# Who prepares the row numbers, who turns first, and how far ahead the dense layers run, in a graph-network kernel

**Profiler page.** The page is one execution under the profiler, slowest core; times in us unless marked ns, Lnnn a source line. Parts: engine busy times, 40 slices in busy tenths (PEclk is TensorE's granted clock), DMA queues, the critical chain, the costliest instruction groups (busy, mean ns, idle before and its releaser), DMA issues.

```text
span 10286.0 us, 192442 instructions
## 1 busy us (share of the span) xinstructions
PE 6689.8 (65%) x46640; PEld 5862.4 (57%) x46640; DVE 6391.9 (62%) x14391; ACT 3616.4 (35%) x10119; POOL 5091.2 (49%) x4833
## 2 busy tenths in 40 slices
PE   7899999900079997555566655566537666556665
PEld 6688889800079997554445554456524555445555
DVE  8899994300066665554776656666568666666656
ACT  0133330000067875333671116811149311671111
POOL 0047778877734445773017750077600577117750
PEclk9999999999999999886898877988769888898876
DMA  9987775566589998776697775977819877997770
GB/s 386 388 243 184 185 185 126 124 158 161 145 265 322 327 322 248 192 191 114 234 358 220 215 156 198 374 213 217 182 48 393 272 218 210 290 357 216 211 164 13
DMA packets 1567390, 2320.64 MB, mean 226 GB/s; under 512 B 974516, under 2 KB 1046056, under 8 KB 1567320
## 3 DMA queue, kind: packets, MB, share of 16 engines
q1 hardware_dynamic: 1227608, 1356.73, 39.1%
q0 software_dynamic: 292608, 911.36, 32.7%
q10 hardware_dynamic: 47104, 51.75, 2.3%
HBM read 1328.55 MB, written 986.78 MB: 225 GB/s over the span
## 4 chain that ended last, share of the span: by engine, by line
POOL 29%; issue 22%; DMA 17%; PE 16%; DVE 7%; ACT 7%; ACTq 2%; DVEq 1%; POOLq 0%; SPq 0%
POOL by_src L588 16%; DMA ring<-gathered,gidx 8%; POOL ring L659 8%; PE ps L767 6%; POOL ring L643 4%; DMA rows<-by_src,gidx 3%; ACT ring L1085 3%; PE ps L845 3%; ACT hring L1095 3%; DMA gathered<-ring 2%; DMA frows<-by_src 2%; PE ps L760 2%; PE ps L683 1%; PE ps L868 1%; DMA bc<-tidrow 1%
## 5 line engine op out<-in xcount | busy, mean ns | idle before, releaser
L659 POOL DMA_INDIRECT ring<-gathered,gidx x2176 | 2314.1, 1063 | 2871.5 <-DMA gathered<-ring 2126.4
L588 POOL DMA_INDIRECT by_src<-prow,ppos x1562 | 1713.0, 1097 | 1113.1 <-DMA ppos<-pos 637.4
L997 ACT COPY gidx<-move 128x4 int32 (+1 forms) x816 | 158.7, 199 | 3713.5 <-DMA ring<-gathered,gidx 2396.7
L1389 DVE TENSOR_REDUCE red<-ps 128x256 f32<-128x768 f32 x680 | 650.0, 956 | 1167.1 <-PE ps L845 944.1
L1468 DVE CAST ring<-ps 128x384 bf16<-128x384 f32 x2176 | 1140.5, 553 | 317.1 <-PE ps L760 247.1
L760 PE MATMUL ps<-hring,oht_g 128*128 128x192 bf16 x8704 | 963.3, 246 | 527.3 <-ACT ring L1085 132.0
L1085 ACT CAST ring<-ps 128x384 bf16<-128x384 f32 x2176 | 1138.0, 525 | 10.4 <-PE ps L760 10.2
L760 PEld LDWEIGHTS ps<-hring,oht_g 128*128 128x128 fp8e4 x8704 | 655.3, 97 | 835.2 <-issue 810.5
L767 PE MATMUL ps<-frows,hring 128*128 128x193 f32 x4352 | 1019.1, 387 | 167.6 <-DMA frows<-by_src 121.8
L728 PE MATMUL ps<-snap,oht_e 98*128 98x98 f32 x3130 | 1056.9, 441 | 0.0
L767 PEld LDWEIGHTS ps<-frows,hring 128*128 128x128 f32 x4352 | 889.8, 234 | 188.0 <-issue 90.7
(11 more groups left out here) (226 smaller groups left out, 12918.8 us busy)
## 6 DMA issues: line engine op xcount, KB each, us to landing
gathered<-ring SPq DMA_DIRECT2D x544, 768.0 KB
by_src<-zeros SPq DMA_DIRECT2D x34, 6272.0 KB, 46.1
frows<-by_src SPq DMA_DIRECT2D x544, 392.0 KB
oht_g<-oht SPq DMA_DIRECT2D x544, 256.0 KB, 5.0
gathered<-got SPq DMA_DIRECT2D x136, 776.0 KB
prow<-in_edge_attr_n SPq DMA_DIRECT2D x284, 352.0 KB
bc<-tidrow ACTq DMA_DIRECT2D x313, 160.0 KB
prow<-in_edge_attr SPq DMA_DIRECT2D x142, 352.0 KB
```

The source lines that it names most:

```text
L588: pool.indirect_dma_start(out=table, out_offset=bass.IndirectOffsetOnAxis(ap=ppos[:, s, j:j + 1], axis=0), in_=prow[:, s, j, :], in_offset ...
L659: pool.indirect_dma_start(out=ring[:, c, :], out_offset=None, in_=gb, in_offset=offsets(g, c % 4)).then_inc(q.got[c], 16)
L1389: return dve.tensor_reduce(red[:, u, :, 0:D], sums_of(bank)[:, :, 0:HW].rearrange("p b (a d) -> p b d a", d=D), AX.X, ALU.add)
```

**Old kernel.**

- median of 3 runs: 10284.52 us (10280.11 to 10292.66)
- the profiled execution: 10287.77 us, span 10286.0 us
- busy: PE 65%, DVE 62%, PE weight loads 57%, GpSimd (POOL) 49%, ACT 35%
- chain that ended last, by engine: POOL 29%, issue 22%, DMA 17%, PE 16%, DVE 7%, ACT 7%
- pass by dst begins, by the chain: 2880 us
- first and last gather of the four sums start at: 5354.6 and 9982.4 us

**Task.**

```python
def _demo_layer(h, src, dst, deg_pos, inv_deg, Wg, Wl, Ws, b):          # three times
    g = h @ Wg
    neigh_mean = segment_sum(h[dst], src, num_segments=n) * inv_deg[:, None]
    extra = neigh_mean @ Wl + h @ Ws
    return elu(g + deg_pos[:, None] * extra + b)
...
x = layernorm(x + L0(x))
# L1: both directions of every edge and one self-loop for each node
seg_sum = segment_sum(concat([x[node_i], stf], 1), node_i)
source_node_vec = seg_sum / max(cnt, 1)
target_vec = concat([x[node_j], ef, et], 1)
neighbors_sum = relu(segment_sum(target_vec @ W1.T + b1, node_i))
x = layernorm(x + concat([neighbors_sum, source_node_vec], 1) @ W2.T + b2)
```

**Modification.** In the pass by src and in the sums GpSimd copies the four row numbers of a group itself and waits for its own copy before the group's gathers; ScalarE's copies there go. In the pass by dst ScalarE still copies them. The feature sums of the `sums` rotate over four banks instead of two. In the pass by dst TensorE turns block b+1 before the feature sum of block b, one semaphore stands for turn, sum and pick, and VectorE reads the picked rows after its own add. In the dense layers the fronts run two groups ahead and TensorE multiplies group i before it turns group i+2; in the last layer the first half of `finish` is put ahead of the next front.

```diff
+            def row_numbers(q, j, g, count):
+                pool.tensor_copy(gidx[:, g, :], gb_row[q.k][:, bass.ds(4 * j, 4)]).then_inc(q.idx, 1)
+                pool.wait_ge(q.idx, count)
+                pool.nop(nofuse=True)
...
                         if c % 4 == 0:
-                            pool.wait_ge(q.idx, 4 * i + (q.q0 + g + 1))
                             if not first:
                                 pool.wait_ge(q.mm, 4 * i + (q.f0 + g - 3))
                             pool.nop(nofuse=True)
+                            row_numbers(q, 4 * i + g, g, 4 * i + (q.q0 + g + 1))
                         pool.indirect_dma_start(out=ring[:, c, :], out_offset=None, in_=gb,
...
             def wide_by_dst(q):                                   # TensorE
-                def body(i, first):
+                def body(i, first, last=False):
                     for c in range(TURN):
                         b, u = TURN * i + c, c % 2
-                        pe.wait_ge(q.oh, b + 1)
-                        if not first or c > 1:
-                            pe.wait_ge(q.oht, b - 1)
-                        turned(q, b, u, 2 + u, oh[:, c % 4])
+                        if not (last and c == TURN - 1):
+                            pe.wait_ge(q.oh, b + 2)
+                            if not first or c > 0:
+                                pe.wait_ge(q.oht, b)
+                            turned(3 - u, oh[:, (c + 1) % 4])
                         pe.wait_ge(q.ohf, b + 1)
...
-                        feature_sum(u, ohf[:, u], rows[:, c % 8]).then_inc(q.mm, 1)
+                        feature_sum(u, ohf[:, u], rows[:, c % 8])
...
-                        pick(4 + 2 * u, oht[:, c % 8, :], hring[:, c % 8, :]).then_inc(q.gmm, 1)
-                loop(pe, body)
+                        pick(4 + 2 * u, oht[:, c % 8, :], hring[:, c % 8, :]).then_inc(q.mm, 1)
+                pe.wait_ge(q.oh, 1)
+                turned(2, oh[:, 0]).then_inc(q.tr, 1)
...
-                        if q.f0 > 0 or not first or g > 1:
-                            pe.wait_ge(feat_add, f - 1)
-                        feature_sum(4 + u, fohf, frows[:, u]).then_inc(feat_mm, 1)
+                        if q.f0 > 0 or not first or g > 3:
+                            pe.wait_ge(feat_add, f - 3)
+                        feature_sum(4 + g, fohf, frows[:, u]).then_inc(feat_mm, 1)
...
-                turn(0, 0)                                        # TensorE, dense layers
-                with pe.Fori(0, NGROUPS // 2 - 1) as half:
+                for u in range(2):
+                    turn(u, u)
+                for u in range(2):
+                    product(u, u, u)
+                    turn(2 + u, u)
+                with pe.Fori(1, NGROUPS // 2 - 1) as half:
                     for u in range(2):
-                        turn(2 * half + (u + 1), 1 - u)
                         product(2 * half + u, u)
...
+                        turn(2 * half + (u + 2), u)
...
                     for u in range(2):                            # ScalarE, dense layers
-                        transposed(q, 2 * half + (q.c0 + u + 2), 1 - u, 1 - u)
+                        act.wait_ge(q.mm, 2 * half + (q.c0 + u + 1))
+                        transposed(q, 2 * half + (q.c0 + u + 3), u, u)
                         group(2 * half + u, u)
...
             def wide_by_dst(q):                                   # VectorE
...
-                            if not first or c > 0:
-                                picked(b - 1, (c - 1) % TURN, first and c < 9)
                             dve.wait_ge(q.mm, b + 1)
                             if not first or c > 0:
                                 dve.wait_ge(q.add, b)
                             to = node_at(at[e], F0, FEAT)
                             dve.tensor_tensor(to, to, ps[:, c % 2, 0:FEAT], ALU.add).then_inc(q.add, 1)
+                            picked(b, c, first and c < 8)
...
                     for u in range(2):                            # VectorE, dense layers
-                        front(2 * half + (u + 1), 1 - u)
+                        dve.wait_ge(q.tr, 2 * half + (q.c0 + u + 1))
+                        front(2 * half + (u + 2), u)
                         back(2 * half + u, u, half)
...
                     for u in range(2):                            # VectorE, last layer
+                        middle_of(2 * half + u, u)
                         front(2 * half + (u + 1), 1 - u)
                         finish(2 * half + u, u)
```

More of the change, by code:

```diff
@@ L281, in __init__ @@
                     self.hc = sem(f"{name}_hc")
-                    self.gmm = sem(f"{name}_gmm")
                     self.g = sem(f"{name}_g")
@@ L637, in body @@
                         if c % 4 == 0:
-                            pool.wait_ge(q.idx, 4 * i + (g + 1))
                             if not first:
@@ L642, in body @@
                             pool.nop(nofuse=True)
+                            row_numbers(q, 4 * i + g, g, 4 * i + (g + 1))
                         pool.indirect_dma_start(out=ring1[:, c, :], out_offset=None, in_=gb1,
@@ L749, in _, with turned @@
                         moves(8 * m + u, u % 2)
-            def turned(q, b, u, bank, one_hots):
+            def turned(bank, one_hots):
                 to = ps[:, bank, :].bitcast(BF16)
@@ L755, in turned @@
                     mm = pe.transpose(to[:, k * P:(k + 1) * P], one_hots[:, :, k], ident_bf[:, :])
-                mm.then_inc(q.tr, 1)
+                return mm
             def pick(bank, one_hots, parts):
@@ L788, in body @@
                         pe.nop(nofuse=True)
-                        pick(4 + 2 * u, oht[:, c % 8, :], hring[:, c % 8, :]).then_inc(q.gmm, 1)
-                loop(pe, body)
+                        pick(4 + 2 * u, oht[:, c % 8, :], hring[:, c % 8, :]).then_inc(q.mm, 1)
+                pe.wait_ge(q.oh, 1)
+                turned(2, oh[:, 0]).then_inc(q.tr, 1)
+                body(0, True)
+                with pe.Fori(1, NI - 1) as i:
+                    body(i, False)
+                body(NI - 1, False, True)
             def wide_by_src(q):
@@ L863, in turn, with product @@
                     mm.then_inc(q.tr, 1)
-                def product(i, u):
+                def product(i, u, nth=2):
                     pe.wait_ge(q.ct, i + (q.c0 + 1))
+                    if q.c0 > 0 or nth > 1:
+                        pe.wait_ge(q.neg, i + (q.c0 - 1))
                     for t in range(NT):
@@ L869, in product @@
                     mm.then_inc(q.mm, 1)
-                turn(0, 0)
-                with pe.Fori(0, NGROUPS // 2 - 1) as half:
+                for u in range(2):
[4 more added lines that the diff above has]
+                with pe.Fori(1, NGROUPS // 2 - 1) as half:
                     for u in range(2):
-                        turn(2 * half + (u + 1), 1 - u)
                         product(2 * half + u, u)
-                turn(NGROUPS - 1, 1)
-                product(NGROUPS - 2, 0)
-                product(NGROUPS - 1, 1)
+                        turn(2 * half + (u + 2), u)
+                for u in range(2):
+                    product(NGROUPS - 2 + u, u)
             def last(q):
@@ L994, in indices @@
             def indices(q, j, g):
-                rows_of = move[2] if q is wide_d else gb_row[q.k]
-                act.copy(gidx[:, g, :], rows_of[:, bass.ds(4 * j, 4)]).then_inc(q.idx, 1)
+                act.copy(gidx[:, g, :], move[2][:, bass.ds(4 * j, 4)]).then_inc(q.idx, 1)
             def wide_by_dst(q):
@@ L1002, in place, with whole @@
                     act.copy(loc[2][:, bass.ds(b * K, K)], rows[:, c % 8, :, LD]).then_inc(q.loc, 1)
-                def whole(b, c, first):
+                def whole(b, c):
                     act.wait_ge(q.oh, b + 1)
-                    if not first:
-                        act.wait_ge(q.mm, b - 1)
                     act.copy(ohf[:, c % 2], oh[:, c % 4].rearrange("p n k -> p k n")).then_inc(q.ohf, 1)
                 def picked(b, c, first):
-                    act.wait_ge(q.gmm, b + 1)
                     if not first and c % 4 == 0:
@@ L1020, in body @@
                         b, u = TURN * i + c, c % 2
-                        act.wait_ge(q.tr, b + 1)
+                        if first and c == 0:
+                            act.wait_ge(q.tr, 1)
+                        else:
+                            act.wait_ge(q.mm, b)
                         if c % 4 == 0 and not (first and c < 8):
@@ L1031, in body @@
                         if not (last and c == TURN - 1):
-                            whole(b + 1, c + 1, first and c < 1)
+                            whole(b + 1, c + 1)
                         if c % 4 == 3 and not last:
@@ L1041, in wide_by_dst @@
                     place(b, b)
-                whole(0, 0, True)
+                whole(0, 0)
                 body(0, True)
@@ L1046, in wide_by_dst @@
                 body(NI - 1, False, True)
```

(34 more changed lines are left out.)

**Forecast.** GpSimd was taken to pace the four sums; 142 - 140 - 50 - 30 gave 78 us shorter, near 10205 us. Leaning to the careful side, it predicted 10220 us, between 10080 and 10390 us.

**Effect.** Run time went up by 2.1%.

The changed kernel took 10497.27 us (median of 8 runs, 10489.28 to 10520.19) against 10284.49 us: ratio 1.0211, 95% interval 1.0199 to 1.0223. It is 213 us slower, outside the range of 10080 to 10390 us.

What follows compares the result with a forecast made beforehand.

Steps and rivals of the forecast that it cites:

- GpSimd paces the sums: In the four sums GpSimd sets the pace: 2176 gathers busy for 2314 us, with 586 us more between them.
- The price of a copy: In the sums, GpSimd's copy and wait cost 0.4 us at about 490 groups: 196 us, less 54, so 142 us longer.
- the pass by src: In the pass by src, 54 us for GpSimd's copies against 57 us of waits for ScalarE removed: nothing.
- the path: If copy and round trip cost 0.8 us, sums lose 340 us, pass by src 50: near 10450 us; slower had chance 0.32.
- The credit against that price: GpSimd's waits for ScalarE's row numbers go away: 54 us in the sums, 57 us in the pass by src.
- The dense layers: In the dense layers, fronts two groups ahead save 140 us of VectorE's 183 us wait for a group's products.
- The step that took off about 1 us in each of 42 groups: In the dense layers, the exponential stands behind a turn just made, about 1 us in each of 42 groups.
- The last layer: In the last layer the next front covers the last product, first products lose some cover: 50 of 86 us saved.
- The pass by dst: In the pass by dst TensorE is the limit and hardly waits; turning the next block first saves perhaps 30 us.
- The four feature banks: In the sums, four feature banks take away a wait not in the profile rows cited: nothing.

**Why the prediction was wrong.**

The main cause of the loss is that GpSimd waits for the end of its own copy in front of every group of gathers. The copy (0.334 us in the mean) and the idle time behind it (0.78 us) stand where an ordinary gap of 0.30 us stood, on the engine that paces the pass by src and the four sums. With the row numbers back on ScalarE and all the rest of the change kept the kernel took 10060.9 us (ratio 0.9774 to the kernel before, which took 10292.4 us beside it); with GpSimd's copies alone put into the kernel before it took 10726.4 us (ratio 1.0424). With the same copies issued one group ahead, so that the one waited for had ended long since, the changed kernel took 10137.6 us (ratio 0.9857) instead of 10497.3.

- **GpSimd paces the sums: right.** Before, its gathers and the gaps between them filled over nine tenths of each sum of 783 to 792 us, and what was put on it came out as longer sums, 875 to 883 us each, while the busy time of VectorE and the number of bytes did not grow.
- **The price of a copy: the step that failed.** The prediction took ScalarE's copy, 0.199 us, and a little more than half of a gap for the wait behind it, and estimated 0.4 us a group; from that it had 142 us for the sums and nothing for the pass by src. In the sums a copy lasted 0.365 us in the mean (198.6 us for 544), and GpSimd then stood idle for 0.784 us: 1.15 us where a gap of 0.31 us had stood, so 0.84 us more at a group. The stages grew by 359 us, or 0.66 us for each of 544 groups, after what went the other way, and by 66 us, or 0.49 us for each of 136; with the copies issued one group ahead the pass by src took 784.6 us, where it was 789.9 before. The copy by itself was sized well: its median is 0.192 us, and against the 94 us by which the copies of the sums last beyond that stand gathers that became 78 us shorter. What was mis-sized is the wait: 0.2 us were put down for it and 0.784 us came. The row that could have warned is not in the profile before, as no gather waited for GpSimd itself there. The prediction did name the path and its time, 10450 us at 0.8 us for a copy and its round trip, but ended its range at 10390 us, short of it.
- **The credit against that price was too large as well.** The prediction set 54 us of waits for ScalarE's row numbers in the sums against the copies. There were 123 such waits, and an ordinary gap of 0.30 us stands in each, 37 us in all; some 17 us were there to be won. In the pass by src 20 of the 57 us stand ahead of the stage's first gather, and that wait stayed, at 19.9 us.
- **How the 359 us come about.** Before, the gathers of the sums had 586 + 105 + 54 = 745 us of idle time ahead of them (gaps, TensorE, ScalarE), the wait for a stage's start left out. After, it is 510 + 425 + 25 + 8 = 968 us (gaps, GpSimd's own copy, and TensorE twice): 223 us more. The copies add some 198 us, and the gathers became shorter by 78 us (2314.1 to 2236.6). From the start of a sum's last gather to the end of the sum it took 112 us in all four, where it took 97: 15 us more. That makes 358 us.
- **The dense layers: right, and close.** 140 us were forecast for the three layers and 159 came. VectorE's wait for the products of a group went from 183 to 7 us. The step that took off about 1 us in each of 42 groups, for an exponential that stands behind a fresh turn, was too careful: that wait rose from 17 to 34 us in all, 0.4 us a group.
- **The last layer: right, a little less.** 50 us were forecast, 37 came. The wait for the last product fell from 86 to 12 us, but the first products lost their cover as was said: 41 us of waits where 3 had been.
- **The pass by dst: nearly nothing.** 30 us were forecast, 12 came. TensorE was busy for 1083 of its 1145 us before and for 1079 after; there was little to turn ahead of.
- **The four feature banks: nothing, as forecast.** With the copies on ScalarE the four sums together were 19 us shorter than before with the banks in; no run had the banks alone.
- **The lower TensorE clock in the sums went with the wait and did not set the pace.** The granted clock there was 0.81 to 0.84 before, 0.77 to 0.78 after, 0.78 to 0.79 with the copies alone, 0.83 to 0.85 with the copies on ScalarE, and 0.81 to 0.83 with the copies on GpSimd one group ahead. GpSimd's waits for TensorE in the sums fell from 105 us before to 34 us after, so it was not TensorE that held it up. That the clock fell because TensorE got its rows more slowly is argued from this order and not shown apart.

So no term came out with the other sign, though one put at nothing, the pass by src, was 66 us. The sum went wrong on the price of the copy and its wait: forecast -78 us from +142 - 220, measured +213 us from +425 - 207, with some 5 us in the other stages and in the difference between the profiled run and the medians.

The page "GPSIMD Engine Reference" of the Trainium skill, section "Instruction dispatch", says that completion "gates whatever *waits on the instruction's semaphore*" and that it does not hold back the next Pool instruction. The traces agree: 0.16 us pass from a copy's end to the next gather where that gather waits for an earlier copy, 0.78 us where it waits for this one.

**What to carry to other kernels.**

A wait of an engine for its own last instruction is a round trip and is priced as one, not as one more instruction: on GpSimd it cost 0.78 us behind a copy of 0.19 us. Work that moves onto the engine that paces a stage is to be issued one turn ahead of its use, with a slot more in its buffer; that alone turned 1.0211 into 0.9857 here. And when a change has several parts, the stage table of two traces prices those that lie in different stages; two that share a stage, as the copies and the four banks do here, need a run that parts them.

**What the runs showed of the hardware.**

A small copy on GpSimd can be drawn out to the end of a VectorE instruction that began before it. In the changed kernel, in order of time:

```profile
5703.69 1.22 DVE L1383 TENSOR_TENSOR oh_s<-loc,iota_loc 128x2048 bf16<-128x2048 bf16 x1
...
5703.86 1.08 POOL L609 COPY gidx<-move 128x4 int32 x1
```

The one-hot ends at 5704.91 us and the copy, which takes 0.19 to 0.20 us elsewhere, at 5704.94 us. Over all 680 copies the median is 0.192 us, the longest 1.285 us and the mean 0.334 us, so this is at most 0.14 us a copy (0.17 us in the sums), less than a quarter of the 0.78 us behind it. Most of it is no added time either: beyond their medians the gathers of the four sums lasted 255 us before, and the gathers and copies together 270 us after (176 and 94). The page "SBUF — State Buffer" of the Trainium skill, section "SBUF: two separate sides", says that VectorE, in an operation with two inputs in SBUF, and GpSimd share a pair of ports under an exclusive lock, and that the one that comes second is blocked for the whole instruction. These two rows agree with that.
